# A graph network on one core: VectorE clears the attention sums inside the projection's loop, and the second gather is issued ahead of the wide decision

### What is the reference?

```python
x = x + _L0_gnn_ref(_layernorm(x, axis=-1), src, dst, edge_weight, ...)
x = x + _L0_ffn_ref(_layernorm(x, axis=-1)[None], ...)[0]
x = x + _L1_gnn_ref(_layernorm(x, axis=-1), src, dst, L1_gnn_W, L1_gnn_a_src, L1_gnn_a_dst)
x = x + _L1_ffn_ref(_layernorm(x, axis=-1)[None], ...)[0]

def _L1_gnn_ref(h, src, dst, W, a_src, a_dst):
    z = jnp.einsum('ni,hio->nho', h, W)                  # the projection, 4 heads of 64
    e_src = jnp.einsum('nho,ho->nh', z, a_src)
    e_dst = jnp.einsum('nho,ho->nh', z, a_dst)
    e = jax.nn.leaky_relu(e_src[src] + e_dst[dst], negative_slope=0.01)
    m = segment_max(e, dst, num_segments=n)
    e_exp = jnp.exp(e - m[dst])
    denom = segment_sum(e_exp, dst, num_segments=n)
    alpha = e_exp / denom[dst]
    msg = alpha[:, :, None] * z[src]                     # the second gather: rows of z by src
    out = segment_sum(msg, dst, num_segments=n)          # the sums that are cleared first
    return out.reshape(n, N_HEADS * OUT_DIM)
```

### What was edited?

VectorE waits for the experts' last use of A and then clears one tile's 260 columns after each norm2; the loop over the tiles is written out in place of a loop with four tiles to a turn. GpSimd's single memset is gone. The first eight units of the second gather (32 transfers) are issued as soon as all of zTab has been stored, ahead of the flag's load and branch. attend loads four words per body (two in the first) in place of six (four in the first); only the first four were used.

```diff
-            pool.wait_ge(s1_ready, TOPK * FQ * (CHUNKS + 1))
-            nc.gpsimd.memset(A[:, 0:T * ROW], 0.0).then_inc(h2_zero, 1)
             for j in range(4):
                 pool.wait_ge(z_stored[j], 16 * of_slot(j, 4))
 
 
+            def rows2(u):
+                j = u % RING2
+                if u >= RING2:
+                    pool.wait_ge(slot_free, BUNITS - FREED + u - RING2 + 1)
+                for c in range(UB * SUB):
+                    pool.indirect_dma_start(R2[:, j * UB * SUB + c, :], None, zTab,
+                                            bass.IndirectOffsetOnAxis(ap=SRCT[:, u * UB * SUB + c:u * UB * SUB + c + 1], axis=0)).then_inc(rows_in[j], 16)
+            for u in range(RING2):
+                rows2(u)
             pool.wait_ge(wide_ready, 1)
             is_wide = load_wide(mybir.EngineType.Pool)
             with pool.If(is_wide > 0):
...
-            for u in range(BUNITS):
-                j = u % RING2
-                if u >= RING2:
-                    pool.wait_ge(slot_free, BUNITS - FREED + u - RING2 + 1)
-                for c in range(UB * SUB):
-                    pool.indirect_dma_start(R2[:, j * UB * SUB + c, :], None, zTab,
-                                            bass.IndirectOffsetOnAxis(ap=SRCT[:, u * UB * SUB + c:u * UB * SUB + c + 1], axis=0)).then_inc(rows_in[j], 16)
+            for u in range(RING2, BUNITS):
+                rows2(u)
...
-            over(dve, T, 4, norm2)
-
+            dve.wait_ge(s1_ready, TOPK * FQ * (CHUNKS + 1))
+            for t in range(T):
+                norm2(t, t % 4, t // 4)
+                nc.vector.memset(A[:, t * ROW:(t + 1) * ROW], 0.0).then_inc(h2_zero, 1)
...
-            dve.wait_ge(h2_zero, 1)
+            dve.wait_ge(h2_zero, T)
...
-                v = words_of(nc, where_tab, 0 if first else n * HALF - LAG, HALF if first else HALF + LAG, mybir.EngineType.DVE)
+                v = words_of(nc, where_tab, 0 if first else n * HALF - LAG, HALF - LAG if first else HALF, mybir.EngineType.DVE)
```

### Where does the old version spend its time?

One profiled execution on the slowest core, in us unless ns is written; L12 is line 12 of the kernel. 1 busy time (PEld: TensorE's weight loads), 2 busy tenths in 40 slices (PEclk: granted clock), 3 DMA queues, 4 the chain that ended last, 5 costly groups with the idle time before them and its releaser, 6 DMA issues.

```text
span 5158.0 us, 99862 instructions
## 1 busy us (share of the span) xinstructions
PE 3523.6 (68%) x16584; PEld 2464.0 (48%) x16585; DVE 3206.8 (62%) x10591; ACT 1570.1 (30%) x6173; POOL 3367.6 (65%) x3535
## 2 busy tenths in 40 slices
PE   3666666666666666879985666666666666665698
PEld 2444444444444444446664444544444454444357
DVE  5666666656666566773345666666666666666774
ACT  3110000000000000442134555555555555554232
POOL 3777777777777777014336777777777777776550
PEclk9888888878788788969997878777777777778898
DMA  5333333333333333000015555555555555554001
GB/s 163 104 104 104 104 104 105 104 105 104 104 104 104 104 104 104 5 17 1 0 36 155 159 158 158 162 158 158 158 162 158 158 161 155 161 162 131 1 0 50
DMA packets 218827, 560.54 MB, mean 109 GB/s; under 512 B 61555, under 2 KB 90485, under 8 KB 218430
## 3 DMA queue, kind: packets, MB, share of 16 engines
q0 software_dynamic: 151520, 417.33, 28.9%
q10 hardware_dynamic: 29952, 109.07, 6.2%
q1 hardware_dynamic: 36958, 30.73, 1.9%
HBM read 536.64 MB, written 20.26 MB: 108 GB/s over the span
## 4 chain that ended last, share of the span: by engine, by line
POOL 59%; issue 20%; PE 15%; DVE 3%; SPq 1%; DMA 0%; ACT 0%; DVEq 0%; POOLq 0%; ACTq 0%
POOL A L678 30%; POOL G L627 29%; PE PB L1737 3%; PE PB L1750 3%; PE PB L1937 2%; PE PB L1862 2%; PE PB L1869 2%; PE PB L1682 1%; PE PB L1774 1%; PE PB L1873 0%; POOL HST L687 0%; DVE XH L1196 0%; DVE BS L752 0%; DVE PB L870 0%; PE PB L1710 0%
## 5 line engine op out<-in xcount | busy, mean ns | idle before, releaser
L678 POOL DMA_INDIRECT A<-zTab,A x1564 | 1536.7, 983 | 544.0 <-issue 543.5
L627 POOL DMA_INDIRECT G<-hTab,A x1564 | 1493.0, 955 | 519.0 <-issue 476.1
L1640 PE MATMUL PB<-G,S 128*128 x3328 | 1215.2, 502 | 727.8 <-DVE A L827 292.1
L1640 PEld LDWEIGHTS PB<-G,S 128*128 128x128 f32 x3328 | 730.5, 243 | 915.3 <-issue 829.2
L1830 PE MATMUL PB<-G,w 128*128 128x260 f32 x1664 | 668.2, 542 | 485.7 <-DVE A L1149 200.3
L1542 ACT ACTIVATE G<-A,G 128x64 f32 x3328 | 816.9, 333 | 19.9 <-issue 11.2
L837 DVE TENSOR_TENSOR A<-A,PB 128x384 f32 x832 | 458.9, 552 | 574.9 <-PE PB L1642 572.7
L1830 PE MATMUL PB<-G,S 128*128 128x260 f32 x1664 | 579.1, 498 | 201.8 <-DVE G L1174 198.7
L825 DVE TENSOR_SCALAR S<-iota,DLS,WS 128x128 f32<-128x128 f32 x1664 | 597.6, 359 | 182.8 <-issue 83.9
L1830 PEld LDWEIGHTS PB<-G,w 128*128 128x128 f32 x1664 | 399.6, 262 | 624.1 <-DVE A L1149 298.9
L1353 ACT ACTIVATE DLS<-A 128x4 f32 (+1 forms) x416 | 85.4, 205 | 1792.2 <-PE PB L1642 1788.1
(11 more groups left out here) (332 smaller groups left out, 3707.6 us busy)
## 6 DMA issues: line engine op xcount, KB each, us to landing
rows<-dlTab ACTq DMA_DIRECT2D x104, 512.0 KB
HST<-dlTab ACTq DMA_DIRECT2D x104, 512.0 KB
G<-hTab,A POOLq DMA_INDIRECT x1564
A<-zTab,A POOLq DMA_INDIRECT x1564
zTab<-G SPq DMA_DIRECT2D x49, 130.0 KB, 1.9
hTab<-G SPq DMA_DIRECT2D x49, 128.0 KB, 1.7
XH<-in_x_dram SPq DMA_DIRECT2D x3, 2048.0 KB, 15.9
out_dram<-XH SPq DMA_DIRECT2D x48, 128.0 KB
```

What stands on the lines that cost most here:

```text
L627: pool.indirect_dma_start(GU[:, j * UB * SUB + c, :], None, hTab, bass.IndirectOffsetOnAxis(ap=SRCT[:, u * UB * SUB + c:u * UB * SUB + c + ...
L678: pool.indirect_dma_start(R2[:, j * UB * SUB + c, :], None, zTab, bass.IndirectOffsetOnAxis(ap=SRCT[:, u * UB * SUB + c:u * UB * SUB + c + ...
L1640: nc.tensor.matmul(PB[g][:, 0:D], S[:, g, b, :], G[:, ds(row + b * D, D)], start=(b == 0), stop=(b == SUB - 1))
```

### How fast was the old version?

| | |
|---|---|
| Time before, median of 3 (lowest, highest) | 5161.63 us (5156.61, 5162.16) |
| The profiled execution | 5159.8 us, its span 5158.0 us |
| Busy share of the span | PE 68%, DVE 62%, ACT 30%, POOL 65% |
| The chain that ended last, largest lines | POOL A L678 30%, POOL G L627 29%, issue 20% |
| Projection's stretch, 2662 to 2722 us | PE busy 58.87 us, DVE 19.80, ACT 37.30, POOL 0 |
| Stores to zTab (L532), x49 | 130.0 KB each, 1.9 us from issue to landing |

### What did the forecast say?

Bound by one serial chain: last layer statistics, 49-tile projection, second gather issued by GpSimd. Gains 8.9 + 1.7 + 0.4 - 0.3 = 10.7 us take 5161.6 to 5151 us, range 5145 to 5156.

### Did it help?

The edit hardly moved the run time (-0.46%).

The changed kernel takes 5134.07 us (median of 6 runs, 5129.95 to 5138.48) beside 5157.26 us for the kernel before in the same comparison (6 runs, 5154.49 to 5162.16). The ratio is 0.9954, with a 95% interval of 0.9944 to 0.9964: some 24 us faster, where 10.7 us were forecast. One run of a kernel with four words and the multiply from PSUM, further down, took 5442.84 us at a granted clock of 0.62 beside 0.80 to 0.82 in all others, and is left out of its comparison.

What follows compares the result with a forecast made beforehand.

Steps and rivals of the forecast that it cites:

- VectorE's fewer register loads are off the chain: In attend, VectorE's fewer loaded words were said to lie off the serial chain; the sum gives them no term.
- their 983 ns: Second gather: GpSimd issues 1564 transfers at 983 ns each, so an earlier first transfer should arrive at the end almost whole.
- The memset and the 9.07 us tensor_scalar: Last layer statistics: without GpSimd's memset, VectorE's L780 falls from 9.07 to about 0.2 us, gaining 8.9 us on the chain.
- The clearing in the loop: 49-tile projection: VectorE clears 128x260 per tile in 0.2 to 0.4 us, fitting its 0.70 us idle per tile.
- The 0.3 us set down for the loop's start: Projection loop's start: moving the clearing to VectorE loses at most some 0.3 us, subtracted in the sum.
- The 0.4 us that the sum has for TensorE's shorter idle: TensorE's shorter idle may give some tenths back; the sum adds 0.4 us of gain.
- The way to the slower side: Projection loop: VectorE's memsets over 0.7 us apiece pace it at about 1.4 us, losing 15 us: 5166 us; slower 0.03.
- The early start: Second gather: first transfer goes 3.0 us earlier, less about 1.3 us for load and branch, net 1.7 us gained.
- The 1.3 us: Second gather: GpSimd's flag load and branch, now following the 32nd transfer, cost about 1.3 us there.
- The 3.0 us: Second gather: first transfer at about 2724.5 in place of 2727.48, 3.0 us earlier.
- The 1.9 us that the prediction took: Before the second gather: a store lands about 1.9 us after its issue; z's last copy ends near 2721.8.
- its 2724.5: Second gather: forecast start of the first transfer, about 2724.5 us on the timeline, in place of 2727.48.

### Why was the prediction right and wrong?

The kernel got about 24 us faster (5134.07 beside 5157.26 us), where 10.7 us, to 5151 us, were forecast. The direction was right, the forecast size less than half of the measured one.

**The step that failed: "VectorE's fewer register loads are off the chain".** The prediction gave this term nothing, with no reason beyond those words: it saw that GpSimd's transfers pace the gather, and took their 983 ns as fixed, whatever VectorE does. The change loads four words in place of six into VectorE's registers in each body of the gather's loop. These loads are the main cause of the measured gain: the kernel before with two words fewer per body and nothing else took 5140.65 us beside 5156.91 us, ratio 0.9967 (0.9955 to 0.9979), some 17 of the 24 us, and its mean transfer fell from 983 to 972 ns. With the six words back and the rest of the change kept, the kernel took 5148.12 us, only 8 us faster than before: what the forecast did count came out near its 10.7 us, and the term that it left out is the rest.

**How they act.** A gather that GpSimd issues is paced by GpSimd's own time per transfer, and VectorE can lengthen that. VectorE multiplies each block's gathered rows by their weights in a 128x512 tensor_tensor, two to a body, with both operands in SBUF. A transfer over 1.1 us that began during it, or just ahead of it, ended about 1.5 us after the multiply's start; the longest took 1.63 us beside the median of 0.946 us. With one of the multiply's operands taken from PSUM, which leaves the attention's weights out but keeps the length (680 ns), no transfer that began in a multiply took over 1.1 us, where 100 had. The mean fell to 960 ns, and the kernel was 35 us faster (ratio 0.9932, 0.9915 to 0.9948). In that form four words were no faster than six (0.9937, 0.9917 to 0.9957), so the loads act through this multiply. Two words are 0.44 us of VectorE's time right ahead of the first of them, in each of 208 bodies; that moves it against a transfer which begins every 1.25 us. With nothing but the loads changed, transfers that began between 0.13 us before and 0.40 us after the start of a body's first multiply fell from 106 to 70, and the transfers' excess over 946 ns at these first multiplies from 35.4 to 18.3 us, 17 us less, which is the gain. The Trainium skill, "SBUF — State Buffer", section "Who interferes with whom", says that a VectorE instruction with two SBUF inputs contends with a GpSimd instruction that reads SBUF; the trace agrees for the indirect transfer, whose indices lie in SBUF, with 1.35 us in place of 0.95 us. That reading the indices is what waits is inferred from where the transfer ends, not shown.

It is not a price per word: with eight words per body the kernel took as long as with six (ratio 1.0001, 0.9991 to 1.0011). So the size of this term hangs on how the two loops fall against each other, and that it was a gain of 17 us was in part luck. Why the four-word position is the better one stays open. What the traces show is that the first multiply of a body waited for ScalarE's exponent in 28 to 37 of 62 or 63 bodies with four words, in 15 to 24 with six, and in 2 with eight; whether this is what keeps it apart from the transfers' starts is not shown.

**The memset and the 9.07 us tensor_scalar: right.** The forecast was that without GpSimd's memset beside it this tensor_scalar of row statistics would be short, and 8.9 us gained. The tensor_scalar fell to 0.19 us, and the stretch from row statistics to TensorE's first turn from 12.22 to 3.34 us, 8.9 us. By timed runs, the clearing moved alone is worth 7 to 8 us (ratio 0.9984, 0.9975 to 0.9993), which agrees. The three tensor_tensor rows ahead of it ran in 0.25, 0.21 and 0.25 us inside the same memset (0.25, 0.21 and 0.24 us without it). The same section of that page of the Trainium skill has tensor_scalar among the operations that can contend for the pair of ports shared with GpSimd; the trace agrees, with 9.07 us beside the memset and 0.19 us without it.

**The clearing in the loop: right.** Forecast at 0.2 to 0.4 us a tile in a hole of 0.70 us, it takes 0.28 us, and from TensorE's first turn to ScalarE's last copy the projection lasted 59.6 us before and 58.9 us after. The 0.3 us set down for the loop's start were not lost: TensorE's first turn began 0.56 us after the first normalised tile did, before and after. The 0.4 us that the sum has for TensorE's shorter idle came as 0.6 us. The way to the slower side, a loop paced by VectorE at 1.4 us a tile, didn't come.

**The early start: small, and mis-sized in one term.** Forecast: first transfer 3.0 us earlier, less 1.3 us for the flag's load and branch after the 32nd transfer, net 1.7 us. The 1.3 us were wrong. In the profile after, GpSimd's 31st to 34th transfers follow each other with the usual 0.30 us between them, and the chain of waits has the flag's load at 2738.18, while the 20th transfer was just ending; so GpSimd's sequencer had run ahead of the transfers, and the load cost nothing. The 3.0 us came as 2.7: from ScalarE's last copy to the first transfer it was 5.65 us before and 2.96 us after. In two other kernels that start early it was 4.5 and 4.6 us, a gain of only 1.1 and 1.0 us, as the last store took 4.2 and 4.3 us to land there beside 2.7 us in the kernel after and 2.5 us in the one before. The 1.9 us that the prediction took is the median of all 49 stores; with it the first transfer would be due at 2723.7 us, and the 0.8 us up to its 2724.5 are in no term. Alone, the early start measured 0.9997 (0.9988 to 1.0006): 1.7 us would fit, and so would none.

These pieces of the kernel after's chain of waits (start us, us, what) show the flag's load (L454) after the 20th transfer:

```profile
2737.14 1.01 POOL A L665
2738.18 0.49 POOLq L454
2738.75 0.98 issue
2739.74 0.95 POOL A L665
```

These rows of its timeline span the 32nd transfer (the one at 2752.28):

```profile
2751.03 0.95 POOL L665 DMA_INDIRECT A<-zTab,A  x1 [0.30 <-issue]
2752.28 0.95 POOL L665 DMA_INDIRECT A<-zTab,A  x1 [0.30 <-issue]
2753.53 0.94 POOL L665 DMA_INDIRECT A<-zTab,A  x1 [0.30 <-issue]
2754.78 1.04 POOL L665 DMA_INDIRECT A<-zTab,A  x1 [0.30 <-issue]
```

### What carries over to other kernels?

When GpSimd paces a stretch by issuing gathers, compare the mean of its transfers with their median: 983 against 946 ns over 1564 transfers was 58 us of delay, and it named a cost that the chain of waits booked as GpSimd's own work. Look in the timeline for what VectorE runs when a long transfer begins, and try to take one operand of that instruction from PSUM, or to move it; no kernel here does the first and still gives the reference's result, so its 35 us are what there is to look for and not yet a gain. A small edit on an engine that doesn't pace the stretch can be worth more than the edit that the change was about, but where it shifts one loop against another, as here, its sign has to be measured. And an instruction that takes far longer than its twins in the same block (9.07 us beside 0.19 us) is the first place to look for an engine that is held up by another.

### What did the runs show of the hardware?

- VectorE's 128x512 tensor_tensor with both operands in SBUF lengthens GpSimd's indirect transfers that begin in it (1.1 to 1.46 us, the longer the nearer to its start they begin, and 1.62 and 1.63 us for two that began 0.12 us ahead of it; median of all 0.946 us); the same instruction with one operand in PSUM doesn't (100 of them over 1.1 us before, then none; mean of all 960 ns).
- Replacing VectorE's tensor_scalar one-hots by tensor_tensor left GpSimd's mean at 985 ns with six words, though each of those then has two SBUF operands too; they are short (286 ns). The excess outside the multiplies rose all the same, from 11.8 to 14.5 us with six words and from 12.1 to 23.3 us with four.
- A register load from SBUF costs VectorE 0.22 us a word: medians of 0.97, 1.41 and 1.85 us for four, six and eight words.
- GpSimd's load of the flag and its branch did not interrupt a queue of transfers (0.30 us between them throughout), while before, with nothing queued, 1.6 us passed from the decision to the first transfer.
